# Values of two head pairs in one projection, expert weights broadcast by DMA, in a three-part decoder block

**Trace summary.** How to read it: one execution, slowest core, us unless ns; L and a number is a source line. 1 busy time by engine, 2 the same in 40 slices (tenths; PEclk the granted TensorE clock), 3 DMA queues, 4 the chain that set the end, 5 groups by cost and what they waited for, 6 DMA issues and landing times. The chain is left out here.

```text
span 937.8 us, 15647 instructions
## 1 busy us (share of the span) xinstructions
PE 855.5 (91%) x5244; PEld 570.1 (61%) x5244; DVE 553.7 (59%) x911; ACT 382.7 (41%) x592; POOL 514.1 (55%) x427
## 2 busy tenths in 40 slices
PE   3398987899999999999999989788999999999997
PEld 3255555555555555555555545766777777777775
DVE  5458678455665665555665663477555555555554
ACT  2366663444454445444444445442222222222222
POOL 2245454667777787777777777722334334334330
PEclk9789997999999999999999999999999999999999
DMA  4000000000000000000000000201111111111101
GB/s 158 0 2 1 0 0 23 1 18 0 2 17 0 17 0 17 0 17 0 0 0 0 0 1 1 70 35 34 36 48 50 34 50 50 34 50 50 34 34 45
DMA packets 10922, 21.79 MB, mean 23 GB/s; under 512 B 2480, under 2 KB 5296, under 8 KB 10672
## 3 DMA queue, kind: packets, MB, share of 16 engines
q1 hardware_dynamic: 10896, 21.45, 7.1%
HBM read 20.40 MB, written 1.05 MB: 23 GB/s over the span
## 5 line engine op out<-in xcount | busy, mean ns | idle before, releaser
L544 POOL TENSOR_TENSOR acc<-acc,pT 128x1024 f32<-128x1024 f32 x96 | 228.6, 2382 | 29.6 <-ACT pT L781 19.9
L1148 DVE TENSOR_REDUCE nmx<-banks 128x1 f32<-128x512 f32 x256 | 164.5, 686 | 134.8 <-PE banks L1503 134.7
L781 ACT ACTIVATE pT<-banks 128x1024 f32<-128x1024 f32 x128 | 124.8, 1025 | 94.4 <-PE banks L1540 89.1
L608 POOL CAST wf_h<-wf_raw 128x512 fp32r<-128x512 f32 x64 | 44.5, 695 | 180.0 <-PE banks L1787 119.3
L1551 PE MATMUL banks<-pT,v_f 128*64 128x512 f32 x512 | 123.8, 605 | 0.0
L1825 PE MATMUL banks<-nT_h,wf_h 128*128 128x512 f32 x272 | 118.8, 437 | 1.7 <-DVE hid L1284 1.7
L1827 PE MATMUL banks<-nT_h,wf_l 128*128 128x512 f32 x272 | 107.5, 395 | 0.0
L1826 PE MATMUL banks<-nT_l,wf_h 128*128 128x512 f32 x272 | 106.5, 391 | 0.0
L1289 DVE TENSOR_TENSOR hid_l<-hid,hid_h 128x512 fp32r<-128x512 f32 x68 | 67.2, 988 | 47.5 <-ACT hid_h L901 47.5
L901 ACT ACTIVATE hid_h<-hid 128x512 fp32r<-128x512 f32 x68 | 43.0, 632 | 123.6 <-DVE hid L1287 111.8
L1278 DVE TENSOR_TENSOR gc<-banks,sg 128x512 f32<-128x512 f32 x64 | 44.3, 692 | 68.9 <-ACT sg L897 66.6
(11 more groups left out here) (239 smaller groups left out, 1752.4 us busy)
## 6 DMA issues: line engine op xcount, KB each, us to landing
wf_raw<-wf_dram SPq DMA_DIRECT2D x34, 384.0 KB, 3.0
wraw<-wx_dram SPq DMA_DIRECT2D x8, 384.0 KB, 3.0
x_sb<-x_dram SPq DMA_DIRECT2D x2, 512.0 KB, 4.2
ctxT<-ctxT_dram SPq DMA_DIRECT2D x1, 1024.0 KB, 7.1
out_dram<-y_out SPq DMA_DIRECT2D x4, 256.0 KB, 2.5
sel<-sel_dram SPq DMA_DIRECT2D x1, 768.0 KB, 6.1
wqkv<-wqkv_dram SPq DMA_DIRECT2D x1, 384.0 KB, 6.4
wp<-wp_dram SPq DMA_DIRECT2D x1, 256.0 KB, 6.6
```

What stands on the lines that cost most here:

```text
L544: pool.tensor_tensor(dst, left, this, ALU.add).then_inc(add_ok, 1)
L781: act.activation(pT[:, kb].rearrange("p h t -> p (h t)"), banks[:, r:r + 2].rearrange("p h t -> p (h t)"), ACT.Exp).then_inc(ex_ok, 1)
L1148: dve.tensor_reduce(nmx[:, s // QB, h, s % QB:s % QB + 1], banks[:, bank + h], AX.X, ALU.max, negate=True)\
```

**Timings so far.**

- median of 3 runs: 941.85 us (939.5 to 943.93)
- the profiled execution's own time: 939.88 us
- its span: 937.8 us
- TensorE (PE) busy, share of the span: 855.5 us, 91%
- VectorE (DVE): 553.7 us, 59%
- GpSimd (POOL): 514.1 us, 55%
- ScalarE (ACT): 382.7 us, 41%
- DMA, mean: 23 GB/s

**Task.**

```python
x = x + attn(layernorm(x))                       # 16 heads of 16, window 128
# cross-attention: x (2, 512, 256), context kv (2, 1024, 128)
qh, kh, vh = heads(q @ Wq), heads(kv @ Wk), heads(kv @ Wv)     # 16 heads of 64
attn = softmax(einsum('bhnd,bhmd->bhnm', qh, kh) * 64**-0.5)
x = x + einsum('bhnm,bhmd->bhnd', attn, vh) @ Wo + bo
# feed-forward: combine (tokens, 32) holds the weights of the 6 experts chosen, 0 elsewhere
for gu, dn, c in experts:
    g, u = xf @ gu[:128].T, xf @ gu[128:].T
    acc = acc + c[:, None] * (silu(g) * u @ dn.T)
x = x + acc + shared(xf)
```

**Patch.** Four edits. The values of two head pairs (256 columns) are projected together: a group of four units has eight value jobs of two key blocks, in its first and last unit, instead of two jobs of four key blocks in every unit. The token weights of the routed experts, beyond the first one, go through DRAM and come back by a DMA that broadcasts one expert's row of 1024 floats to 128 partitions (512 KB); the first expert's are spread by two float32 matmuls with a row of ones. The reciprocals of the row sums, four to a unit, are taken two and two instead of three and one. The row sums (`sum_exps`) come between the first two weighing blocks, and the last row maxima before, instead of after, weighing blocks 4 and 5. The down projection takes both products with the high part first. The bfloat16 splitting of the weights and the selectors' load are gone.

```diff
-            def v_job(pair, b, a):
-                pe.wait_ge(wv_ok, pair + 1)
-                wv = pair_cols(KC + 1)
-                for t in range(4):
-                    src = slice(b * M + (4 * a + t) * P, b * M + (4 * a + t + 1) * P)
-                    mm = three_products(pe, banks[:, MISC, t * P:(t + 1) * P],
-                                        [(ctx_h[:, src], ctx_l[:, src], wx_h[:, wv], wx_l[:, wv])])
+            def v_job(group, b, a):
+                pe.wait_ge(wv_ok, (group + 1) * VPAIRS)
+                for t in range(2):
+                    src = slice(b * M + (2 * a + t) * P, b * M + (2 * a + t + 1) * P)
+                    mm = three_products(pe, banks[:, MISC, t * VPAIRS * P:(t + 1) * VPAIRS * P],
+                                        [(ctx_h[:, src], ctx_l[:, src], wv_h[:], wv_l[:])])
                 mm.then_inc(v_ps, 1)
...
+            def pe_group(g, first=False, last=False):
+                for j in range(GROUP_UNITS):
...
+                    values = (g, 1) if j == 0 else (g + 1, 0) if j == GROUP_UNITS - 1 and not last else None
...
-                        v_job(pair1, nb, 0)
-                    weigh_x(unit, b, 0)
-                    weigh_x(unit, b, 1)
+                    if values:
                         pe.wait_ge(k_out, k_count(unit + 1, 1))
+                        v_job(*values, 0)
+                    weigh_x(unit, g, j, 0)
                     if earlier:
...
                         sum_exps(unit - 1, nb)
+                    weigh_x(unit, g, j, 1)
+                    if values:
...
+                        v_job(*values, 1)
...
-                        v_job(pair1, nb, 1)
-                    weigh_x(unit, b, 2)
-                    weigh_x(unit, b, 3)
+                    if values:
+                        pe.wait_ge(v_out, v_count(*values, 1))
+                        v_job(*values, 2)
+                    weigh_x(unit, g, j, 2)
+                    weigh_x(unit, g, j, 3)
+                    if values:
+                        pe.wait_ge(v_out, v_count(*values, 2))
+                        v_job(*values, 3)
...
                         q_job(unit + 2, p + 1, b)
-                    weigh_x(unit, b, 4)
-                    weigh_x(unit, b, 5)
                     if more:
                         next_max(unit + 1, nb, 7)
-                    if not last:
+                    weigh_x(unit, g, j, 4)
+                    weigh_x(unit, g, j, 5)
+                    if more2:
                         pe.wait_ge(q_out, unit + 3)
                         k_job(p + 1, b, 0)
...
                     if not first:
-                        invert_sum(unit - 2, b, 3)
+                        for i in (2, 3):
+                            invert_sum(unit - 2, b, i)
...
                     if not (first and b == 0):
-                        for i in range(3 if more else 4):
+                        for i in range(2 if more else 4):
                             invert_sum(unit - 1, nb, i)
...
-            def weigh_gate(n, c):
+            def weigh_gate(n, c, i, j):
+                if c == 0:
+                    dve.wait_ge(c_in[j], (i - 1 + j) * 16)
                 dve.wait_ge(sg_ok, n + 1)
-                dve.wait_ge(c_ps, n + 1 - 2 * SHARED)
+                dve.tensor_tensor(gc[:, c], c_bc[:, j, c * T:(c + 1) * T], sg[:, c], ALU.mult).then_inc(gc_ok, 1)
...
+            def load_comb(e, j):
+                sp.dma_start(c_bc[:, j], comb_dram[one_of(e - SHARED)].rearrange("o n -> (o n)").partition_broadcast(P))\
+                    .then_inc(c_in[j], 16)
...
+            load_comb(SHARED + 1, 1)
+            with sp.Fori(2, EXPERTS // 2) as i:
                 for j in range(2):
                     sp.wait_ge(wdn_ok, i * 2 + j - 1)
...
+                    sp.wait_ge(gc_ok, i * 4 + j * 2 - 6)
+                    load_comb(i * 2 + j, j)
...
-            def spread_weight(n, c, e):
...
-                pe.matmul(banks[:, C_BANK], sel[:, bass.ds((e - SHARED) * P, P)], combT[:, c * 512:(c + 1) * 512],
-                          start=True, stop=True).then_inc(c_ps, 1)
+            def spread_first(c):
+                pe.wait_ge(combT_ok, c + 1)
+                pe.matmul(banks[:, C_BANK], one_row[:], combT[0:1, c * T:(c + 1) * T], start=True, stop=True).then_inc(c_ps, 1)
...
             def down(n, j, c, e):
-                pe.wait_ge(hlo_ok, n + 1)
+                pe.wait_ge(hh_ok, n + 1)
...
                 for f in range(KC):
...
+                    product(wf_h, hid_h, f, start=first)
+                    product(wf_l, hid_h, f)
+                pe.wait_ge(hlo_ok, n + 1)
+                for f in range(KC):
+                    mm = product(wf_h, hid_l, f)
                 mm.then_inc(d_ps, 1)
```

More of the change, by code:

```diff
@@ L38 @@
 KB = M // P
-QKV_X = (KC + 2) * P
+QK_X = (KC + 1) * P
+QKV_X = QK_X + P
 WPAIR = QKV_X + C
+VPAIRS = 2
+GROUPS_X = PAIRS // VPAIRS
+GROUP_UNITS = VPAIRS * B
+V_JOBS = 4
 CTX_PIECE = B * M // NT
@@ L82, in mk_decoder @@
         ctx_l = sb("ctx_l", [P, B * M], F32R)
[L85 to L97, removed]
+        outputs = ExitStack()
+        on_h = sb("on_h", [P, 4, T], F32R, outputs)
+        on_l = sb("on_l", [P, 4, T], F32R, outputs)
+        outputs.close()
+        k_h = [sb("k_h0", [P, M], F32R)]
+        k_l = [sb("k_l0", [P, M], F32R)]
+        q_h = [sb("q_h0", [P, T], F32R)]
+        q_l = [sb("q_l0", [P, T], F32R)]
+        v_f = [sb("v_f0", [P, KB, VPAIRS * P], F32)]
         def sa(name, shape, dt):
@@ L281, in mk_decoder @@
         sc_ok = sem("sc_ok")
-        parts_ok = sem("parts_ok")
+        comb_ok = sem("comb_ok")
+        one_ok = sem("one_ok")
+        c_ps = sem("c_ps")
+        comb_out = sem("comb_out")
+        c_in = [sem("c_in0"), sem("c_in1")]
         combT_ps = sem("combT_ps")
@@ L356, in k_count, with v_count @@
             return unit * 2 + c + 1
-        def v_count(unit, a):
-            return unit * 2 + a + 1
+        def v_count(group, b, a):
+            return group * (B * V_JOBS) + b * V_JOBS + a + 1
         def max_count(unit, s):
@@ L409, in _ @@
             sp.dma_start(ebias[:], ins["ebias"].partition_broadcast(P)).then_inc(gate_in, 16)
-            sp.dma_start(sel[:], ins["sel"]).then_inc(gate_in, 16)
             for j in range(2):
                 sp.dma_start(wf_raw[:, j], ins["wf"][j]).then_inc(wf_in[j], 16)
-            with sp.Fori(1, EXPERTS // 2) as i:
+            def load_comb(e, j):
+                sp.dma_start(c_bc[:, j], comb_dram[one_of(e - SHARED)].rearrange("o n -> (o n)").partition_broadcast(P))\
+                    .then_inc(c_in[j], 16)
+            for j in range(2):
+                sp.wait_ge(wdn_ok, j + 1)
+                sp.dma_start(wf_raw[:, j], ins["wf"][2 + j]).then_inc(wf_in[j], 16)
+            for b in range(B):
+                sp.wait_ge(combT_ok, b + 1)
+                sp.dma_start(comb_dram[:, b * T:(b + 1) * T], combT[:, b * T:(b + 1) * T]).then_inc(comb_out, 16)
+            sp.wait_ge(comb_out, 16 * B)
+            load_comb(SHARED + 1, 1)
+            with sp.Fori(2, EXPERTS // 2) as i:
                 for j in range(2):
@@ L521, in split_w, with split_v @@
                 split(wx_h[:, cols], wx_l[:, cols], raw_w(pair, cols.start, cols.stop), base, (ready, 1), waits)
-            WQ, WK, WV = (0, KC), (KC, KC + 1), (KC + 1, KC + 2)
+            def split_v(pair, member, base, waits):
+                cols = slice(member * P, (member + 1) * P)
+                split(wv_h[:, cols], wv_l[:, cols], raw_w(pair, QK_X, QKV_X), base, (wv_ok, 1), waits)
+            WQ, WK = (0, KC), (KC, KC + 1)
             def split_wo(pair, base):
@@ L564, in _, with pool_group @@
                 pool.tensor_tensor(xt, xt, bo_b[:].unsqueeze(1).broadcast_to([P, TILES, C]), ALU.add).then_inc(bias_ok, 1)
-            def pool_pair(p, first=False, last=False):
+            def pool_group(g, first=False, last=False):
                 psteps[0] = 0
[L568 to L571, removed]
+                base = g * PER_GROUP + first_split
+                for j in range(GROUP_UNITS):
+                    unit, p, b = g * GROUP_UNITS + j, g * VPAIRS + j // B, j % B
+                    more_pairs = not (last and j >= B)
+                    tail = last and j == GROUP_UNITS - 1
+                    if b == 0 and more_pairs:
                         split_w(p + 1, base, WQ, wq_ok, [(wx_in, p * 16 + 32), (q_ps, unit + 2)])
                     add_exps(unit, b, 1)
-                    if not first and not (last and b == 1):
+                    if not (first and j < 2) and not tail:
                         normalise(unit - 2, b)
@@ L577, in pool_pair @@
                     add_exps(unit, b, 3)
-                    if b == 0 and not last:
+                    if b == 0 and more_pairs:
                         split_w(p + 1, base, WK, wk_ok, [(k_ps, k_count(unit + 1, 1))])
-                    if b == 1 and not last:
+                    if b == 1 and more_pairs:
```

(147 more changed lines are left out.)

70 lines of the change are left out of this document (32 added, 38 removed).

**Forecast.** TensorE was taken to bound both cross-attention and feed-forward. The terms 21 + 8 + 12.5 summed to 41.5 us saved, of which about 37 were kept: likeliest 905 us, range 893 to 920.

**Outcome.** New time over old: 0.9607, so faster.

The changed kernel takes 905.25 us (median of 4 runs, 901.21 to 910.73) against 942.89 us before in the same comparison (939.5 to 945.51): a ratio of 0.9607, 95% interval 0.9546 to 0.9667. 905 us had been forecast.

What follows compares the result with a forecast made beforehand.

Steps and rivals of the forecast that it cites:

- Feed-forward, 12.5 us forecast: Feed-forward: 64 spreading matmuls of 0.229 us each go, 14.7 us in all, less an estimated 2 us.
- The two single-row matmuls at the start: Feed-forward: two single-row float32 matmuls replace the first spreading matmuls and cost an estimated 2 us.
- the late weights that were named as the way to be slower: Feed-forward: 512 KB broadcasts land late, TensorE waits 2 us for each of 31 experts, 62 us; about 962 us; slower 0.04.
- Values, 21 us forecast: Cross-attention: six wide matmuls shorten a value job from 1.49 to 0.83 us; over 32 jobs 21 us go.
- The wait for the maxima, up to 13 us forecast: Cross-attention: earlier last maxima hide the 0.86 us idle before each unit's transposes, up to 13 us over 15 units.
- 5 us off: Cross-attention: two reciprocals between the maxima of steps 4 and 5 cost 0.7 us in each of eight units, 5 us back.
- The reserve of 4.5 us: Whole kernel: of the 41.5 us sum about 37 were kept, since other engines' waits may be larger than seen.

**Why the prediction came out at the measured time, and which step of it failed.**

The forecast was 905 us, and 905.25 us was measured. The main cause is the one that it named, matmul time that leaves an engine which bounds both stages: in cross-attention TensorE's busy time fell by 18.0 us (394.7 to 376.6), and the stretch of the feed-forward fell by 11.2 us (312.0 to 300.8). The stretch of cross-attention fell from 407.9 to 382.9 us, so another 7.0 us there are waits that went. But in cross-attention the matmul time is gained only if the chain of row maxima, reciprocals and row sums does not begin to hold TensorE: with the paired values as the only edit there, the stretch was 414.6 us.

**Feed-forward, 12.5 us forecast (14.7 less 2, rounded down): right in its main term.** Taking the spreading matmul out of the half-step shortened it from 4.407 to 4.166 us, 14.7 us over 61 half-steps, as forecast. With the old feed-forward put back the stretch was 312.0 us again. The new order of the products in the down projection went in and out with it; TensorE's waits for the low parts were 0.8 us in all before, so the order can have given little. The two single-row matmuls at the start were held to cost 2 us, and 14.7 - 11.2 = 3.5 us went. This depended on the clock: where it stayed at its full level, in three kernels, the stretch was 297.6 to 297.7 us, 14.3 us below the old one; in the changed kernel it fell to its lower level around the second of them, and 3.1 us went. The broadcasts landed within 4.2 us, and an expert lasts 8.3 us, so the late weights that were named as the way to be slower did not happen.

**Values, 21 us forecast: somewhat too large, and not to be had by themselves.** A value job went from 1.49 to 0.91 us, where 0.83 had been worked out: its wide matmuls start 0.12 us apart and not 0.1135, and its start and end take 0.19 us and not 0.15. That is 18.6 us in all, 18.0 by TensorE's busy time. With only the matmuls made narrow again, the stretch grew by 16.2 us. But with the paired values as the only edit to cross-attention, it was 6.7 us longer than before. TensorE waited 17.3 us more there: 7.0 for the maxima of a step, which come behind three reciprocals, 5.8 for the join of the two halves of the maxima, 4.5 for row sums; and 7.4 of the 18.0 us of busy time went with a mean granted clock of 0.98 instead of 1.00. This is the step that failed: the sum added the terms as if each held without the others.

**The wait for the maxima, up to 13 us forecast: 8.9 us, and an interplay that it did not name.** TensorE's waits for the joined maxima fell from 13.4 to 4.5 us. With the last maxima asked for late again the stretch grew by 24.3 us, and with three reciprocals ahead and one later again by 11.0 us, of which 4.1 are waits for the join. The greater part of the 24.3 us is GpSimd's: the join reads two operands in SBUF, and where GpSimd's addition over the key blocks (2.4 us) was running, the join ended with it, after up to 2.35 us instead of 0.17. Pairing the values leaves two units of four shorter on TensorE, and in these the late join fell into an addition; TensorE then waited 1.9 to 3.2 us for 8 columns, and after a wait of 2.73 us its matmuls also started 0.42 instead of 0.24 us apart for some 3 us. Before the change the join's median was 0.17 us, GpSimd's additions having mostly ended by then. With late maxima and a join over one operand, nothing else altered, the stretch fell from 407.2 to 387.9 us: 11.8 us less waiting for the join, and 7.5 us less busy time for the same matmuls, at a mean granted clock of 1.00 instead of 0.98. This shows the cause of these 19.3 us. The early maxima are then worth 387.9 - 382.9 = 5.0 us; the rest is protection from the blocked join, which in the changed kernel is still 0.90 us long in the median, but mostly hidden.

The Trainium skill, in SBUF — State Buffer, § Who interferes with whom, states that a VectorE instruction with two SBUF inputs contends with a GpSimd instruction that reads SBUF, by an exclusive lock on a shared pair of ports, and that a `tensor_reduce` on trn2 never contends. The traces agree: the join of two operands ended at 328.59 us with the addition that ended at 328.56, and the reduction took 0.171 to 0.173 us in all 16 units.

The prediction also took 5 us off because the two reciprocals left ahead of the maxima of step 5 would hold the light units. This did not show: in a light unit VectorE went from the reciprocals to the maxima without a gap and TensorE lost some 0.2 us; over the stretch its waits for the maxima of a step rose by 1.4 us, all of it in one wait near the end.

That the forecast met the time is in part luck. The two stretches gained 25.0 + 11.2 = 36.2 us of the 41.5 that were summed, the values and the wait for the maxima falling short (18.0 for 21, 8.9 for 13) and a loss not coming (1.4 for 5). The reserve of 4.5 us, kept without a row for it, made up for most of that. The stretches that the change leaves alone took 2.1 us back, and the medians lie 37.6 us apart where the two traced executions lie 34.2 apart.

Left open: the moved row sums and the order within the down projection were not tried by themselves, nor early maxima, or the values alone, together with the join of one operand. The shares of the waits with the values alone are read from one trace.

**What to carry to other kernels.**

When an edit shortens the bounding engine's work in some rounds of a loop, ask for each chain that crosses engines where it will now fall relative to the other engines' long instructions; by itself, a saving of 18 us became a loss of 6.7 us, through 17.3 us of new waits on three such chains and 7.4 us at a lower clock. A tiny VectorE instruction on two SBUF operands can cost as much as the GpSimd instruction that it meets, so give it one operand (here a reduction over both halves) or put independent work of the bounding engine behind its request. Test edits of one change one at a time and also alone: here undoing three of them one by one costs 16.2, 24.3 and 11.0 us in a stretch that gained 25.0 in all.

**What the runs showed of the hardware that was not expected.**

Around the second single-row matmul of the first routed expert the granted clock fell in the changed kernel, and did not with the same instructions in the kernel with narrow values. Of the six traces with these instructions three have the longer feed-forward stretch of 300.8 us (changed, last maxima late, reciprocals three and one) and three the shorter one of 297.6 to 297.7; with one trace for each kernel, what decides between them stays open. The windows view after (length; busy us of PE, PEld, DVE, ACT, POOL; granted clock, DMA share, GB/s):

```profile
620.00:640.00 20.00, 18.97 (x66) 12.63 (x65) 8.48 (x11) 4.74 (x9) 3.85 (x5) 0.83 0.32 98
```

A mean of 0.83 is the lower level (1.2 of 2.4 GHz) for about 0.17 / 0.5 x 20 = 7 us. It begins at about 628.4 us; TensorE had done eight transposes to 32 rows, waited 0.77 us, run the first single-row product and some five matmuls of 512 columns, as in the other kernel. Its timeline there, and that of the kernel with narrow values:

```profile
629.34 2.07 PE L1785 MATMUL banks<-combT,one_row 1*128 1x512 f32 x2
...
631.93 0.63 PE L1889 MATMUL banks<-nT_l,wf_h 128*128 128x512 f32 x1
632.36 0.63 PE L1890 MATMUL banks<-nT_h,wf_l 128*128 128x512 f32 x1
```
```profile
647.97 1.12 PE L1787 MATMUL banks<-combT,one_row 1*128 1x512 f32 x2
...
649.37 0.40 PE L1891 MATMUL banks<-nT_l,wf_h 128*128 128x512 f32 x1
649.61 0.40 PE L1892 MATMUL banks<-nT_h,wf_l 128*128 128x512 f32 x1
```

The steps of 0.43 us instead of 0.24, with the product itself at 2.07 instead of 1.12, account for the 3.1 us by which the feed-forward stretches differ (300.8 and 297.7).

A value matmul of 256 columns started 0.12 us after the one ahead of it, where one of 128 columns took 0.11 us before: twice the columns cost almost no more time, as the forecast had read from the output projection.
